# Local attention layers: the second half of the query/key turns goes behind the value products, and a row normalisation behind the squares

## The chip, the cores and the metric

The kernel runs on one core of a Trainium2 chip. The metric is the device time of one execution in microseconds (us), from the first to the last instruction of the core with a few microseconds around them. Three executions of the kernel before took 6604.60, 6609.12 and 6607.73 us, with a median of 6607.73 us.

## What is computed

The reference is four transformer layers on one residual stream of 8 batches by 256 tokens by 128 channels in float32. Each layer adds an attention branch and a feed-forward branch to the stream. The change touches one branch only, the feed-forward branch of the third layer, which is itself a small model of DEPTH = 6 layers with local attention (16 heads of 64, windows of 32 tokens that look at their own window and the one before). Cut to what matters:

```python
def attn_layer(x, Wqkv, qs, ksc, Wo):
    q, k, v = heads(x @ Wqkv)                       # 16 heads of 64
    q = l2norm(q) * qs; k = l2norm(k) * ksc
    q = q * cos * scale + rotate_half(q) * sin * scale
    k = k * cos / scale + rotate_half(k) * sin / scale
    out = local_attention(q, k, v)                  # windows of 32, softmax, values
    return out.reshape(b, n, INNER) @ Wo

def ffn_layer(x, g, bln, W1, b1, W2, b2):
    xn = (x - mean) / sqrt(var + 1e-05) * g + bln
    a, gate = split((xn @ W1) + b1)
    return a * gelu(gate) @ W2 + b2

for i in range(DEPTH):                              # 6
    x = attn_layer(shift_tokens(x), Wqkv[i], q_scale[i], k_scale[i], Wo[i]) + x
    x = ffn_layer(shift_tokens(x), ln_g[i], ln_b[i], W1[i], b1[i], W2[i], b2[i]) + x
```

## The kernel before, in words

The program is a row of stages, one after the other. The stage of the change is `local_layers`; in the trace its instructions write and read tiles whose names begin with `l_`. It works through 6 layers of 16 iterations, 96 iterations g in all, one for each layer and batch of 256 tokens. Every engine has its own in-order program, written out by hand, and the engines meet at semaphores: `wait_ge` on one engine against `then_inc` on another. On TensorE (`pe`) a hardware loop runs over g = 0 to 94 (`run`, L864 to L872), and the 96th iteration follows it without prefetching.

An iteration has two halves, o = 0 and o = 1, each with eight heads, and works on three batches at different depths: it attends for half h = 2g + o, projects queries, keys and values for half h + 2, and runs the feed-forward layer of an earlier batch beside them.

TensorE's order in `iteration` (L1206 to L1239) is, for each half:

- `project_rows(h+2, o, 0)` (L1072): queries and keys as rows, two groups of matmuls;
- `scores(h, o)` (L1101): 64 small products, in the trace 128 pairs of a weight load and a matmul;
- `project_rows(h+2, o, 1)` (L1072), then for o = 0 `ups(g)` (L1154, L1159): the "up" half of the feed-forward hidden layer, which is written over the banks that held the gates;
- `project_v` (L1078);
- for o = 0 `output(g)` (L1141), for o = 1 `turn_x` (L1063), `give(g)` (L1186) and `gates(g)` (L1154);
- `turn_probs` (L1113): transposes of the softmax weights; for o = 1 `third_gate(g)` (L1159) behind it;
- `turn_qk(h+1, ...)` (L1087): transposes of the rotated queries and keys of the next half, 16 of 128x128 in four groups of four. Tiles `rot` 0 and 1 are its first eight turns (a = 0), tiles 2 and 3 its last eight (a = 1). They go through the banks `t_p[0]` and `t_p[1]`, which have to be empty again (`t_freed`) before the next group;
- for o = 0 `turn_normed(g)` (L1149), then `weigh(h, o)` (L1128): the values weighed, 64 small products, again 128 pairs.

ScalarE (`act`, L1346 to L1376) goes through an iteration thus: `open_gates(g)` (L1320, L1324), three Gelu activations that read the gates from PSUM and free the banks which `ups` then writes; a table load for Exp and a tiny activation (L1348); then for each half the exponentials (L1285), copies of values, squares (L1267), `move_probs` (L1290), `move_qk` (L1279, four copies from `t_p` into `qk`), for o = 0 `move_normed` (L1302), for o = 1 `normalise_rows(g+1)` (L1313, four Identity activations with scale and offset that produce the rows for the next iteration's `turn_normed`), `move_heads` (L1295). After the halves it takes the squares of the next iteration's first rows (L1267). Its loop turns around behind these.

VectorE rotates the rows (L1402, L1406), masks the scores and finds their maxima (L1435, L1439), multiplies gates and ups (`hide_rows`, L1467), sums squares and exponentials (L1411, L1444) and inverts them. GpSimd adds, normalises and scales (L1000, L1007, L1014, L1020). SyncE issues the transfers.

Four waits matter around the change, each on the left engine:

```python
pe.wait_ge(t_freed[i], fill + a)        # turn_qk: bank copied out by ScalarE
pe.wait_ge(f_freed, 3 * g + 1)          # ups: Gelu has read the gates
pe.wait_ge(g_freed, 2 * g + 1)          # ups: and the third gate
act.wait_ge(heads_filled, 4 * h + 4)    # move_heads: weigh is done
```

Of the kernel before, what the change touches and what calls it, by code (L numbers as in the profile page):

```python
# [28 lines left out]
ACT = mybir.ActivationFunctionType  # L29
AX = mybir.AxisListType.X  # L30

P = 128
# [63 lines left out]
def tile_of(n):  # L96
    return slice(n * P, (n + 1) * P)
# [680 lines left out]
def local_layers(core, name, t, y, base, w, fw, gains):  # L778
# [30 lines left out]
    with ExitStack() as ctx:  # L809
# [64 lines left out]
        with nc.Block() as block:  # L874
# [183 lines left out]
            def _(pe):  # L1058
# [22 lines left out]
                def turn_qk(u, s, fill):  # L1081
                    for a in range(2):
                        for i in range(2):
                            pe.wait_ge(rot_ready, 4 * u + 2 * a + i + 1)
                            pe.wait_ge(t_freed[i], fill + a)
                            for n in range(4):
                                last = nc.tensor.transpose(t_p[i][:, tile_of(n)], rot[s][2 * a + i][:, tile_of(n)],  # L1087
                                                           core.ident[:])
                            last.then_inc(t_filled[i], 2)
# [100 lines left out]
                def start():  # L1190
# [9 lines left out]
                    turn_qk(0, 0, 2)  # L1200
# [7 lines left out]
                def iteration(g, last=False):  # L1208
                    for o in range(2):
# [25 lines left out]
                        if more:  # L1235
                            turn_qk(h + 1, 1 - o, turned + 1)
                        if o == 0:
                            turn_normed(g)
                        weigh(h, o, turned)  # L1239

# [15 lines left out]
            def _(act):  # L1256
# [18 lines left out]
                def move_qk(o, fill):  # L1275
                    for a in range(2):
                        for i in range(2):
                            act.wait_ge(t_filled[i], 2 * (fill + a + 1))
                            nc.scalar.activation(qk[o][:, :, 2 * a:2 * a + 2, W + i * P:W + (i + 1) * P],  # L1279
                                                 t_p[i][:].rearrange("p (n h s) -> p n h s", n=2, h=2), ACT.Copy)\  # L1280
                                .then_inc(t_freed[i], 1)
# [45 lines left out]
                def start():  # L1327
# [14 lines left out]
                    move_qk(0, 2)  # L1342
                    move_x(1, 1)

                def iteration(g, last=False, squared_next=True):
# [3 lines left out]
                    for o in range(2):  # L1349
# [17 lines left out]
                        if o == 0 or not last:  # L1367
                            move_qk(1 - o, turned + 1)
                        if o == 0:
                            move_normed(g)  # L1370
                        else:
                            normalise_rows(g + 1)
                        move_heads(h, o)
                    if not last and squared_next:
                        square(2 * g + 4, 0, 0)
                        square(2 * g + 4, 0, 1)  # L1376

# [1213 lines left out]
```

## Time and profile before

| what | value |
|---|---|
| median of three executions | 6607.73 us |
| lowest and highest of the three | 6604.60, 6609.12 us |
| profiled execution: span from first to last instruction | 6601.2 us |
| median less that span | 6.5 us |
| TensorE busy | 5949.6 us, 90% of the span |
| VectorE busy | 4789.0 us, 73% |
| ScalarE busy | 4065.0 us, 62% |
| GpSimd busy | 2856.5 us, 43% |
| mean granted TensorE clock | 0.972 of full speed |

The profiled execution is recorded by its span alone; its time with what lies around the span is taken as the median's. The page of the profile gives busy time by engine, the span in 40 slices, and groups of instructions by source line. "Busy" of TensorE (PE) is modelled from pipelined matmuls, so it is close to full whenever the engine has work queued, and its idle time is what is to be read. PEld is the weight load of TensorE, which runs beside the matmuls. In a row of the timeline stand the start in us, the busy time in us, engine, line, operation, output and inputs, the number of instructions merged, and in brackets the engine's idle time before them with what ended it; "issue" there means that no release was found, as in a sequencer's own work or a wait that this profile does not resolve.

### The profile page before, as it was taken

Reading aid. Unit: us, or ns where it says so; the run is one execution under the profiler, and the core shown is the slowest. Engines: PE = TensorE matmul, PEld = TensorE weight load, DVE = VectorE, ACT = ScalarE, POOL = GpSimd, SP = SyncE. Lnnn points to the kernel's source line nnn. Section 1 sums busy time; section 2 is a strip of 40 time slices with the busy share of each in tenths; the row PEclk is TensorE's granted clock in tenths of the full one; section 3 lists DMA queues with packets and bytes.
Section 4 is the critical chain, followed back from the end, with each engine's and each line's share of the span. In section 5 each row is a group of like instructions: output and inputs, shape, how many; then the busy total and the mean of one; then the engine's idle time right before and its main releaser. Section 6 shows DMA issues by size and latency. Waiting matters only on the chain. (4 is left out here: it accounts for less than half of the span.)

```text
span 6601.2 us, 218185 instructions
## 1 busy us (share of the span) xinstructions
PE 5949.6 (90%) x78558; PEld 4221.8 (64%) x78558; DVE 4789.0 (73%) x13795; ACT 4065.0 (62%) x10042; POOL 2856.5 (43%) x2915
## 2 busy tenths in 40 slices
PE   6999987888998899999999999999999999599898
PEld 4666665666665566666666666666666666477675
DVE  4555535555665788888888888888888888478287
ACT  4777645777323566666666666666666666366365
POOL 0000010000000577777777777777777777230120
PEclk9999988999999999999999999999999999699899
DMA  1000000000001343343334334333433433010310
GB/s 35 27 27 26 22 29 28 29 29 29 13 10 45 86 107 98 85 118 91 94 94 108 97 86 118 91 94 92 111 96 87 118 91 95 25 40 15 97 34 23
DMA packets 297443, 435.36 MB, mean 66 GB/s; under 512 B 56750, under 2 KB 139966, under 8 KB 296318
## 3 DMA queue, kind: packets, MB, share of 16 engines
q1 hardware_dynamic: 280958, 405.64, 23.3%
q0 software_dynamic: 7936, 24.28, 1.2%
q10 hardware_dynamic: 8448, 4.20, 0.2%
q8 instruction: 51, 0.84, 0.1%
q14 instruction: 50, 0.41, 0.0%
HBM read 256.81 MB, written 111.28 MB: 56 GB/s over the span
## 5 line engine op out<-in xcount | busy, mean ns | idle before, releaser
L1000 POOL TENSOR_TENSOR l_rot<-l_rot,l_by_sin 128x512 f32<-128x512 f32 x768 | 961.5, 1273 | 126.4 <-DVE l_by_sin L1406 126.4
L1007 POOL TENSOR_TENSOR l_rot<-l_rot,l_norms 128x512 f32<-128x512 f32 x768 | 786.3, 1055 | 454.9 <-DVE l_norms L1427 454.9
L1072 PE MATMUL bank<-w_w,l_x 128*128 (+1 forms) x1536 | 811.0, 637 | 86.7 <-issue 56.5
L1402 DVE TENSOR_TENSOR l_rot<-bank,l_cos 128x512 f32<-128x512 f32 x768 | 519.9, 677 | 350.3 <-ACT l_squares L1267 349.0
L402 POOL DMA_DIRECT2D a_w<-in_a x23 | 13.1, 568 | 1478.0 <-PE bank L514 1354.9
L1285 ACT ACTIVATE l_probs<-l_probs 128x512 f32<-128x512 f32 x384 | 241.1, 628 | 587.8 <-POOL l_probs L1014 587.8
L601 ACT ACTIVATE a_probs<-bank,a_neg_max 128x256 f32<-128x256 f32 x780 | 362.5, 475 | 270.8 <-DVE a_neg_max L712 270.8
L1267 ACT ACTIVATE l_squares<-bank 128x512 f32<-128x512 f32 x768 | 458.5, 597 | 108.1 <-PE bank L1072 97.9
L1406 DVE TENSOR_TENSOR l_by_sin<-bank,l_sin 128x512 f32<-128x512 f32 x768 | 522.8, 681 | 0.9 <-POOL l_rot L1000 0.9
L1087 PE MATMUL bank<-ident,l_rot 128*128 128x128 f32 x3072 | 467.7, 281 | 52.0 <-ACT l_probs_t L1290 24.1
L494 PE MATMUL bank<-ident,a_probs 128*128 128x128 f32 x2352 | 372.3, 281 | 148.9 <-DVE a_probs L722 148.9
L1279 ACT ACTIVATE l_qk<-bank 128x512 f32<-128x512 f32 x768 | 448.6, 597 | 91.5 <-PE bank L1087 89.5
L1020 POOL TENSOR_TENSOR l_probs<-l_probs,l_inverse 128x512 f32<-128x512 f32 x384 | 409.6, 1087 | 210.5 <-DVE l_inverse L1446 210.5
L1072 PEld LDWEIGHTS bank<-w_w,l_x 128*128 128x128 f32 x1536 | 248.8, 191 | 374.8 <-issue 369.6
L1411 DVE TENSOR_REDUCE l_square_sums<-l_squares 128x8 f32<-128x512 f32 x768 | 487.3, 676 | 0.0
L1087 PEld LDWEIGHTS bank<-ident,l_rot 128*128 128x128 f32 x3072 | 329.3, 140 | 190.8 <-ACT l_qk L1279 72.2
L712 DVE TENSOR_REDUCE a_neg_max<-bank 128x1 f32<-128x256 f32 x780 | 282.9, 418 | 224.0 <-PE bank L486 215.9
L589 ACT ACTIVATE a_probs_t<-bank 128x512 f32<-128x512 f32 (+1 forms) x656 | 362.6, 565 | 122.8 <-PE bank L494 122.8
L486 PE MATMUL bank<-a_qk 64*128 64x256 f32 (+2 forms) x2660 | 421.9, 382 | 4.2 <-DVE a_qk L664 3.5
L1014 POOL TENSOR_TENSOR l_probs<-l_probs,l_best 128x512 f32<-128x512 f32 x384 | 396.4, 1042 | 43.9 <-DVE l_best L1439 42.2
L465 PE MATMUL bank<-a_x,a_w 128*128 128x256 f32 x1248 | 358.3, 411 | 61.8 <-DMA a_w<-in_a 60.8
L1141 PEld LDWEIGHTS bank<-w_w,l_heads_t 128*128 128x128 f32 x3104 | 356.6, 193 | 84.8 <-issue 84.6
(267 smaller groups left out, 13957.0 us busy)
## 6 DMA issues: line engine op xcount, KB each, us to landing
l_v<-l_values SPq DMA_DIRECT2D x768, 256.0 KB, 4.8
l_values<-l_v_rows SPq DMA_DIRECT2D x192, 512.0 KB, 2.8
a_x<-normed_t SPq DMA_DIRECT2D x320, 128.0 KB, 2.0
l_stage_rows<-inner SPq DMA_DIRECT2D x98, 128.0 KB, 4.5
w_w<-in_w SPq DMA_DIRECT2D x6, 2048.0 KB, 10.3
l_shifted_half<-inner SPq DMA_DIRECT2D x98, 63.5 KB
f_w<-in_f SPq DMA_DIRECT2D x9, 514.5 KB, 3.3
a_w<-in_a POOLq DMA_DIRECT2D x18, 256.0 KB, 2.9
```

The costliest lines, as they stand in the source:

```text
L486: last = nc.tensor.matmul(bank[:, t * SEQ + k0:t * SEQ + k1], queries, qk[p % 2][rows_of_head, keys_at + k0:keys_at + k1], start=True, sto ...
L1000: nc.gpsimd.tensor_tensor(rot[s][n][:], rot[s][n][:], by_sin[n % 2][:], ALU.add).then_inc(summed, 1)
L1007: nc.gpsimd.tensor_tensor(mine, mine, along(norms[s][:, 8 * n:8 * n + 8], HD), ALU.mult)\
L1014: nc.gpsimd.tensor_tensor(mine, mine, along(best[:, e, :], HD), ALU.subtract).then_inc(shifted, 1)
L1020: nc.gpsimd.tensor_tensor(mine, mine, along(inverse[:, e, :], HD), ALU.mult).then_inc(probs_ready, 1)
L1072: nc.tensor.matmul(rows_p[i][:], x[:, tile_of(i)], layer_w(layer, quad * QUAD, QUAD), start=True, stop=True).then_inc(rows_filled, 1)
L1087: last = nc.tensor.transpose(t_p[i][:, tile_of(n)], rot[s][2 * a + i][:, tile_of(n)], core.ident[:])
L1267: nc.scalar.activation(squares[i][:], rows_p[i][:], ACT.Square).then_inc(squared, 1)
L1279: nc.scalar.activation(qk[o][:, :, 2 * a:2 * a + 2, W + i * P:W + (i + 1) * P], t_p[i][:].rearrange("p (n h s) -> p n h s", n=2, h=2), ACT ...
L1402: nc.vector.tensor_tensor(rot[s][2 * a + i][:], rows_p[i][:], cos[:, i, :], ALU.mult)
L1406: nc.vector.tensor_tensor(dst, src[:, :, ::-1, :], table, ALU.mult).then_inc(sin_done, 1)
L1411: nc.vector.tensor_reduce(square_sums[:, 8 * n:8 * n + 8], squares[i][:].rearrange("p (h d) -> p h d", d=HD), AX, ALU.add)\
```

## The change

`turn_qk` and `move_qk` take one half (a = 0 or 1) per call. On TensorE the turns of a = 1 are made behind `weigh`, no longer ahead of it. On ScalarE the copies of a = 1 are made behind `move_heads`, and `normalise_rows(g + 1)` goes from its place ahead of `move_heads` in the second half to the end of the iteration, behind the two squares. No instruction is added or taken away, and VectorE, GpSimd and SyncE keep their programs.

```diff
--- before.py
+++ after.py
@@ -1078,15 +1078,14 @@
                         nc.tensor.matmul(t_p[i][:], x[:, tile_of(i)], layer_w(layer, wv_at + o * QUAD, QUAD), start=True,
                                          stop=True).then_inc(t_filled[i], 2)
 
-                def turn_qk(u, s, fill):
-                    for a in range(2):
-                        for i in range(2):
-                            pe.wait_ge(rot_ready, 4 * u + 2 * a + i + 1)
-                            pe.wait_ge(t_freed[i], fill + a)
-                            for n in range(4):
-                                last = nc.tensor.transpose(t_p[i][:, tile_of(n)], rot[s][2 * a + i][:, tile_of(n)],
-                                                           core.ident[:])
-                            last.then_inc(t_filled[i], 2)
+                def turn_qk(u, s, fill, a):
+                    for i in range(2):
+                        pe.wait_ge(rot_ready, 4 * u + 2 * a + i + 1)
+                        pe.wait_ge(t_freed[i], fill + a)
+                        for n in range(4):
+                            last = nc.tensor.transpose(t_p[i][:, tile_of(n)], rot[s][2 * a + i][:, tile_of(n)],
+                                                       core.ident[:])
+                        last.then_inc(t_filled[i], 2)
 
                 def scores(h, o):
                     for i in range(2):
@@ -1197,7 +1196,8 @@
                     project_rows(1, 1, 0, 0)
                     project_rows(1, 1, 1, 0)
                     project_v(1, 1, 0)
-                    turn_qk(0, 0, 2)
+                    turn_qk(0, 0, 2, 0)
+                    turn_qk(0, 0, 2, 1)
                     pe.wait_ge(x_moved, 1)
                     turn_x(1, 0)
                     pe.wait_ge(tables_ready, 1)
@@ -1233,10 +1233,12 @@
                         if o == 1:
                             third_gate(g)
                         if more:
-                            turn_qk(h + 1, 1 - o, turned + 1)
+                            turn_qk(h + 1, 1 - o, turned + 1, 0)
                         if o == 0:
                             turn_normed(g)
                         weigh(h, o, turned)
+                        if more:
+                            turn_qk(h + 1, 1 - o, turned + 1, 1)
 
                 def finish():
                     for g in range(LAST + 1, LAST + 3):
@@ -1272,13 +1274,12 @@
                         reached(act, v_stored, u * DMA)
                     nc.scalar.activation(v_rows[:, i, :], t_p[i][:], ACT.Copy).then_inc(t_freed[i], 1)
 
-                def move_qk(o, fill):
-                    for a in range(2):
-                        for i in range(2):
-                            act.wait_ge(t_filled[i], 2 * (fill + a + 1))
-                            nc.scalar.activation(qk[o][:, :, 2 * a:2 * a + 2, W + i * P:W + (i + 1) * P],
-                                                 t_p[i][:].rearrange("p (n h s) -> p n h s", n=2, h=2), ACT.Copy)\
-                                .then_inc(t_freed[i], 1)
+                def move_qk(o, fill, a):
+                    for i in range(2):
+                        act.wait_ge(t_filled[i], 2 * (fill + a + 1))
+                        nc.scalar.activation(qk[o][:, :, 2 * a:2 * a + 2, W + i * P:W + (i + 1) * P],
+                                             t_p[i][:].rearrange("p (n h s) -> p n h s", n=2, h=2), ACT.Copy)\
+                            .then_inc(t_freed[i], 1)
 
                 def exps(h, e):
                     act.wait_ge(shifted, 2 * h + e + 1)
@@ -1339,7 +1340,8 @@
                         square(1, 1, i)
                     for i in range(2):
                         move_v(1, i, 1)
-                    move_qk(0, 2)
+                    move_qk(0, 2, 0)
+                    move_qk(0, 2, 1)
                     move_x(1, 1)
 
                 def iteration(g, last=False, squared_next=True):
@@ -1365,15 +1367,16 @@
                             square(h + 2, 1, 1)
                         move_probs(turned)
                         if o == 0 or not last:
-                            move_qk(1 - o, turned + 1)
+                            move_qk(1 - o, turned + 1, 0)
                         if o == 0:
                             move_normed(g)
-                        else:
-                            normalise_rows(g + 1)
                         move_heads(h, o)
+                        if o == 0 or not last:
+                            move_qk(1 - o, turned + 1, 1)
                     if not last and squared_next:
                         square(2 * g + 4, 0, 0)
                         square(2 * g + 4, 0, 1)
+                    normalise_rows(g + 1)
 
                 def finish():
                     for g in range(LAST + 1, LAST + 3):
```

On TensorE, at the end of an iteration's second half (`bank` is a PSUM bank, `l_rot_0` to `l_rot_3` the four tiles of rotated queries and keys, L869 the loop), the kernel before has:

```order
L1159 MATMUL bank<-l_normed_t,w_f 128x256
...
L1087 MATMUL bank<-ident,l_rot_0 128x128 x4
L1087 MATMUL bank<-ident,l_rot_1 128x128 x4
L1084 REGISTER_ALU
L1085 REGISTER_ALU
L1087 MATMUL bank<-ident,l_rot_2 128x128 x4
L1084 REGISTER_ALU
L1087 MATMUL bank<-ident,l_rot_3 128x128 x4
L1120 ISA
L1128 MATMUL bank<-l_probs_t,l_v 64x32 x64
L869 REGISTER_ALU
L869 COMPARE_AND_BRANCH
```

and the changed kernel:

```order
L1158 MATMUL bank<-l_normed_t,w_f 128x256
...
L1086 MATMUL bank<-ident,l_rot_0 128x128 x4
L1086 MATMUL bank<-ident,l_rot_1 128x128 x4
L1119 ISA
L1127 MATMUL bank<-l_probs_t,l_v 64x32 x64
L1083 REGISTER_ALU
L1084 REGISTER_ALU
L1086 MATMUL bank<-ident,l_rot_2 128x128 x4
L1083 REGISTER_ALU
L1086 MATMUL bank<-ident,l_rot_3 128x128 x4
L869 REGISTER_ALU
L869 COMPARE_AND_BRANCH
```

The last eight turns (`l_rot_2`, `l_rot_3`) now stand between the 64 products with `l_v` and the loop's branch; the two register instructions of their waits went with them.

On ScalarE, from the end of the second half through the loop's branch into the next iteration's Gelu (`l_gate`), the kernel before has:

```order
L1279 ACTIVATE l_qk<-bank 128x2x2x128 x2
...
L1279 ACTIVATE l_qk<-bank 128x2x2x128 x2
...
L1313 ACTIVATE l_normed_rows<-inner,l_offset,l_rstd 128x64
L1313 ACTIVATE l_normed_rows<-l_shifted_half,l_offset,l_rstd 128x64
...
L1295 ACTIVATE l_heads_t<-bank 128x4x128 x2
...
L1267 ACTIVATE l_squares<-bank 128x512
...
L1267 ACTIVATE l_squares<-bank 128x512
...
L1390 COMPARE_AND_BRANCH
L1320 ACT_TABLE_LOAD
L1320 ACTIVATE l_gate<-bank,w_f 128x256 x2
L1324 ACTIVATE l_gate<-bank,w_f 128x256
```

and the changed kernel:

```order
L1280 ACTIVATE l_qk<-bank 128x2x2x128 x2
...
L1296 ACTIVATE l_heads_t<-bank 128x4x128 x2
...
L1280 ACTIVATE l_qk<-bank 128x2x2x128 x2
...
L1269 ACTIVATE l_squares<-bank 128x512
...
L1269 ACTIVATE l_squares<-bank 128x512
...
L1314 ACTIVATE l_normed_rows<-inner,l_offset,l_rstd 128x64
L1314 ACTIVATE l_normed_rows<-l_shifted_half,l_offset,l_rstd 128x64
...
L1393 COMPARE_AND_BRANCH
L1321 ACT_TABLE_LOAD
L1321 ACTIVATE l_gate<-bank,w_f 128x256 x2
L1325 ACTIVATE l_gate<-bank,w_f 128x256
```

The four `l_normed_rows` moved from ahead of `l_heads_t` to between the last squares and the table load of the next iteration's Gelu; two copies to `l_qk` moved from ahead of `l_heads_t` to behind it.

## Rows read from the trace of the kernel before

**Rows 1.** Busy time by stretch: the two halves of one iteration (engine, busy us, instructions).

```profile
core 0: us, PE busy (x) PEld busy (x) DVE busy (x) ACT busy (x) POOL busy (x), PEclk, DMA share, GB/s
3069.67:3088.07 18.40, 17.89 (x332) 12.82 (x332) 15.65 (x38) 12.83 (x23) 14.27 (x14) 1.00 0.37 93
3088.07:3105.50 17.43, 15.72 (x320) 10.62 (x313) 14.84 (x37) 11.55 (x23) 13.31 (x15) 1.00 0.37 94
```

**Rows 2.** Groups by line, TensorE, 3000 to 5000 us.

```profile
line engine op names shapes xcount | busy us, mean ns | idle before us <-releasers
L1072 PE MATMUL bank<-w_w,l_x 128*128 x884 | 463.5, 633 | 45.2 <-issue 33.3 <-DVE l_by_sin L1406 9.4
...
L1087 PE MATMUL bank<-ident,l_rot 128*128 128x128 f32 x1776 | 270.6, 282 | 29.8 <-ACT l_probs_t L1290 14.0 <-ACT l_qk L1279 5.6
...
L1154 PE MATMUL bank<-l_normed_t,w_f 128*128 128x256 f32 x444 | 119.5, 392 | 36.2 <-issue 36.2
```

**Rows 3.** Timeline of TensorE, one iteration from 3069.67 to 3105.50 us.

```profile
3069.67 1.98 PE L1072 MATMUL bank<-w_w,l_x 128*128 x4 [0.59 <-issue]
...
3075.10 1.03 PE L1154 MATMUL bank<-l_normed_t,w_f 128*128 128x256 f32 x4
...
3082.02 1.04 PE L1113 MATMUL bank<-ident,l_probs 128*128 128x128 f32 x8
3083.31 2.62 PE L1087 MATMUL bank<-ident,l_rot 128*128 128x128 f32 x16 [0.25 <-ACT l_probs_t L1290]
3085.76 0.38 PE L1149 MATMUL bank<-ident,l_normed_rows 128*128 128x128 f32 x2
3086.08 2.07 PE L1128 MATMUL bank<-l_probs_t,l_v 64*64 64x32 f32 x128
3088.07 1.99 PE L1072 MATMUL bank<-w_w,l_x 128*128 x4
...
3097.61 1.10 PE L1154 MATMUL bank<-l_normed_t,w_f 128*128 128x256 f32 x4 [0.66 <-issue]
...
3100.37 1.14 PE L1087 MATMUL bank<-ident,l_rot 128*128 128x128 f32 x8
3101.65 1.25 PE L1087 MATMUL bank<-ident,l_rot 128*128 128x128 f32 x8 [0.15 <-ACT l_qk L1279]
3102.84 2.07 PE L1128 MATMUL bank<-l_probs_t,l_v 64*64 64x32 f32 x128
3105.50 1.98 PE L1072 MATMUL bank<-w_w,l_x 128*128 x4 [0.59 <-issue]
```

**Rows 4.** Waits of the weight loads, 3000 to 5000 us.

```profile
PEld bank L1154 <- ACT l_gate L1324: 22.1, 53, 0.4
```

**Rows 5.** Timeline of ScalarE, from the turns' copies to the next gates.

```profile
3066.52 1.20 ACT L1279 ACTIVATE l_qk<-bank 128x512 f32<-128x512 f32 x2 [0.21 <-PE bank L1087]
3067.68 0.44 ACT L1313 ACTIVATE l_normed_rows<-inner,l_offset,l_rstd 128x64 f32 x1
...
3068.68 0.42 ACT L1313 ACTIVATE l_normed_rows<-l_shifted_half,l_offset,l_rstd 128x64 f32<-128x64 f32 x1
3069.23 1.08 ACT L1295 ACTIVATE l_heads_t<-bank 128x512 f32<-128x512 f32 x2
...
3071.69 0.60 ACT L1267 ACTIVATE l_squares<-bank 128x512 f32<-128x512 f32 x1 [0.18 <-PE bank L1072]
3072.30 1.28 ACT L1320 ACT_TABLE_LOAD   x1
...
3074.33 0.47 ACT L1324 ACTIVATE l_gate<-bank,w_f 128x256 f32<-128x256 f32 x1
```

**Rows 6.** Timeline of ScalarE, where the first half passes into the second.

```profile
3088.29 1.09 ACT L1295 ACTIVATE l_heads_t<-bank 128x512 f32<-128x512 f32 x2 [1.23 <-PE bank L1128]
3089.32 0.60 ACT L1267 ACTIVATE l_squares<-bank 128x512 f32<-128x512 f32 x1
```

**Rows 7.** Busy time by stretch: another stage, whose loop ends with eight 128x128 matmuls.

```profile
1800.00:1850.00 50.00, 50.00 (x230) 31.62 (x230) 33.27 (x98) 11.34 (x19) 0.00 (x0) 1.00 0.04 12
```

**Rows 8.** Timeline of VectorE and GpSimd, first half.

```profile
3076.58 1.26 DVE L1467 SCALAR_TENSOR_TENSOR l_hidden<-bank,w_f,l_gate 128x256 f32<-128x256 f32 x3
...
3079.93 2.04 POOL L1020 TENSOR_TENSOR l_probs<-l_probs,l_inverse 128x512 f32<-128x512 f32 x2 [1.06 <-DVE l_inverse L1446]
```

## Prediction

> **What bounds the kernel now.** I first read busy time by stretch, for the two halves of one iteration that looks like its neighbours [rows 1]: 18.40 and 17.43 us, 35.83 together. TensorE is busy for 17.89 and 15.72 of it at full granted clock, VectorE for 15.65 and 14.84, ScalarE for 12.83 and 11.55, GpSimd for 14.27 and 13.31. So the first half is TensorE almost without a gap, and the second has 1.7 us of gaps. The stage runs this pattern 95 times.
>
> Then the groups of TensorE, for their idle time [rows 2]. 2000 us hold some 55.8 iterations (2000 / 35.83), so 45.2 us ahead of L1072 is 0.8 each, 36.2 ahead of L1154 0.65, 29.8 ahead of the turns L1087 0.53. The timeline of one iteration puts them in place [rows 3]: 0.59 at the iteration's start, where TensorE comes out of 128 tiny products and turns its loop around; 0.25 ahead of the first turns of each first half, which wait for the weights' copies; 0.15 and a little more around the turns of a = 1, which wait for ScalarE to copy a = 0 out of the same two banks; 0.66 ahead of the gates at 3097.61, which wait for a copy that hangs on the exponentials. The change reaches for the first and the third of these.
>
> Last, what ScalarE does for TensorE at the iteration's end, and whether it has time there. The weight loads of L1154 wait for `l_gate` L1324, 22.1 us in 53 cases [rows 4]: once per iteration `ups` starts the moment the third Gelu is done. The timeline says so to the hundredth: that Gelu ends at 3074.33 + 0.47 = 3074.80 [rows 5], `ups` begins its products at 3075.10 [rows 3]. TensorE loses nothing there now, since its row products end just then, but there is **no slack**. This is the wait I hold for decisive.
>
> **The change part by part**, per iteration.
>
> *Turns of a = 1, first half.* Eight turns without a wait take 1.14 us (the row at 3100.37 [rows 3]). Before: first turn 3083.31, next half's products 3088.07, 4.76 us. After: 1.14 for eight turns, 0.32 for `turn_normed` (3085.76 to 3086.08), 1.99 for `weigh` (3086.08 to 3088.07), 1.14 for the last eight, which find their banks copied long ago: 4.59. Gain 0.17.
>
> *The same, second half.* Before: first turn 3100.37, `weigh` at 3102.84, 2.47 us for the turns. After: 2 x 1.14 = 2.28. Gain 0.19.
>
> *The end of the loop.* The gap of 0.59 stands behind products of 16 ns each (2.07 us / 128); ahead of the same kind of products at 3088.07, where no loop turns, there is no gap [rows 3]. So it is the sequencer's work at the branch, and nothing is queued to cover it. Now eight turns of 0.14 us stand last, 1.14 us of queued work. The nearest row for what that hides is another stage whose loop ends with eight 128x128 matmuls: 50.00 of 50.00 us busy across more than one turn of the loop [rows 7]. Bounds: nothing hidden, 0; all hidden, 0.59. I take 0.59, by that row. The Trainium skill (Runtime: NRT & Kernel Launch, section Instruction fetch mechanics) says that a taken branch to a target outside the two pages of instructions held makes the sequencer fetch before it goes on; this body is much longer than that other stage's, and if the gap is such a fetch it may outlast the cover. No row here shows a fetch; with the gap kept the gain is 0, a rival below.
>
> *ScalarE's copies of a = 1.* They move behind `move_heads`. With T the end of `weigh`, the heads' copies start at T + 0.22 (3088.29 against 3088.07 [rows 3, 6]) and the next instruction 1.03 later (3089.32); two `l_qk` copies take 1.16 more (3066.52 to 3067.68 [rows 5]): T + 2.41. The next half starts on TensorE at T + 1.14, so the first square starts 1.27 behind it, where it was 1.25 (3089.32 - 3088.07). From that square hang the rotation, the scores' maxima, the exponentials and the gates of the second half. Cost 0.02 to 0.1; I take 0.05. The scores want the copies at 1.9 us behind the half's start and have them at 1.3: nothing.
>
> *The four normalising rows.* Before, they ran in ScalarE's idle time while `weigh` was at work: from 3067.68 to 3068.68 + 0.42 = 3069.10, the heads' copies at 3069.23 [rows 5]; free. Now they stand between the second square, which ends at 3072.29, and the table load, which started at 3072.30. Nothing covers them: square, rows, table load, three Gelus, `ups` are one chain. Their length is 1.42 us alone, and at least 1.34 (four steps of a third of 1.00) if the first starts under the square's tail. So the third Gelu ends 1.34 to 1.42 later, and `ups` starts at 3076.5 instead of 3075.10. Does TensorE gain ground before that? Its start moves ahead by the gap that goes, but the second square waits for its products (0.18 in [rows 5]) and moves with it, so the chain is counted from the same start. **Cost 1.40**, between 1.34 and 1.45.
>
> *What is late next.* Queued behind `ups` on TensorE is everything: `project_v`, `output`, the weights' turns. VectorE's `l_hidden` begins at 3076.58; the ups' products now end about 3077.5, so it is 1.0 late, and so are the sums, the inverses and GpSimd's L1020, done at 3079.93 + 2.04 + 1.0 = 3083.0 [rows 8]. TensorE wants the last of these at 3082.02 + 0.6 + 1.4 = 3084.0 [rows 3]: 1.0 us of room, no further wait. ScalarE's exponentials waited for GpSimd anyway and have it still. The normalised rows are wanted by `turn_normed` some ten us later: nothing. No transfer or queue is passed.
>
> Sum: 1.40 + 0.05 - 0.17 - 0.19 - 0.59 = **+0.50 us** per iteration, x 95 = +47 us on a span of 6601.2, that is 6648.7. The median of the runs lies 6.5 above the span, so **6655 us**.
>
> **The rivals.**
>
> *The loop's gap stays* (by the page above, or because the branch is not reached before the turns are done). Sum +1.09, x 95 = +104: 6711 us. For it, the body's length; against it, [rows 7] and the missing gap at 3088.07. Chance 0.13.
>
> *Faster: the Gelu chain has more room than I see.* The mechanism: the four rows overlap with the table load or with the branch, or `ups` has been waiting for something else that ends at the same moment, so the moved rows cost TensorE little, while both gains stand. It decides where the delay of `ups` falls under 0.90 us (0.17 + 0.19 + 0.59 - 0.05). Fully hidden: -0.90 x 95 = -86, 6522 us. For it: "issue" is all that the profile names at several of TensorE's waits, and TensorE shows no idle time at `ups` today. Against: 53 named waits [rows 4], and a table load that starts 0.01 us behind the square [rows 5], so it passes nothing by. Chance 0.10.
>
> *No difference.* The delay of `ups` comes out at 0.8 to 1.0 because the products ahead of it were themselves held up by the banks that VectorE frees. Within 13 us of 6608. Chance 0.07. A difference of 0.2%, 13 us, is about what a measurement of this kernel can tell from none.
>
> *The change does not do what it says*: the order of instructions on both engines shows that it does; no chance kept.
>
> **How the numbers follow.** My forecast has 0.70, with its own range 6630 to 6690 (+0.25 to +0.85 per iteration: part of the gap, 1.2 to 1.45 for the rows). Slower by over 0.2% also holds in the first rival: 0.83. Faster 0.10, no difference 0.07. The range goes from 6622, just above no difference, to 6718, which takes in the kept gap; what lies outside is the faster case, the equal one and a small rest.
>
> **What would show it.** In the changed kernel's profile: idle time of some 1.4 us on TensorE ahead of L1154, named after `l_gate`, once per iteration, the iteration 36.3 us long; the table load of the Gelu starting 1.4 us later behind the squares; no gap ahead of the first L1072; turns of a = 1 without a wait for `l_qk`. I am wrong if `ups` starts within 0.9 us of where it did, counted from the iteration's start; if the 0.59 gap is still there, the second figure holds.

## The result and the profile after

The changed kernel takes 6554.49 us (median of four executions, 6552.06 to 6564.45), the kernel before beside it 6607.04. The ratio is 0.9929, with a 95% interval of 0.9917 to 0.9941: **faster by 52.6 us**. Forecast were 6655 us and a slowdown, with a range of 6622 to 6718. The prediction is wrong in sign.

The page of the profile, its first line:

```profile
span 6562.8 us, 218185 instructions
```

TensorE is busy for 5912.4 us of it (90%), VectorE for 4796.3, ScalarE for 4019.2 and GpSimd for 2856.9.

The span here is 38 us shorter than before's, the medians differ by 53; the profiled execution (6564.45 us) is the longest of its four. The length of the local layers is a steadier measure. ScalarE's tiny Exp activation runs once in each of the 96 iterations. Its rows, by tile (minimum, median and maximum in ns, first and last start in us), before and then after:

```profile
L1348 ACT ACTIVATE l_warm<-ones x96: 202/203/206, 2205.2 to 5636.2; 128x1 f32<-128x1 f32 x96
```

```profile
L1350 ACT ACTIVATE l_warm<-ones x96: 202/203/204, 2201.6 to 5583.7; 128x1 f32<-128x1 f32 x96
```

From first to last that is 3431.0 us before and 3382.1 after, 48.9 less, over 95 iterations 0.51 each. So the effect is in the loop; in these two executions what lies ahead of it is 3.6 us shorter and what lies behind it 14.1 longer, which the change hardly touches. The two halves of one iteration, busy time by stretch (the second half of the iteration before it stands first; columns as in [rows 1]):

```profile
2998.67:3015.12 16.45, 15.38 (x314) 10.53 (x313) 14.03 (x32) 9.60 (x19) 13.74 (x16) 1.00 0.41 100
3015.12:3033.95 18.83, 17.76 (x333) 13.03 (x333) 16.58 (x43) 14.29 (x28) 13.85 (x13) 1.00 0.39 91
```

The first half went from 18.40 us to 18.83, the second from 17.43 to 16.45; together 35.83 became 35.28. I had forecast 19.63 and 16.70. Signs and places are right in both halves; the sum is not. The idle time of TensorE by line, against [rows 2]:

```profile
L1072 PE MATMUL bank<-w_w,l_x 128*128 x902 | 468.8, 627 | 36.3 <-DVE l_by_sin L1409 29.0
L1086 PE MATMUL bank<-ident,l_rot 128*128 128x128 f32 x1792 | 253.8, 280 | 14.1 <-ACT l_probs_t L1291 14.1
...
L1153 PE MATMUL bank<-l_normed_t,w_f 128*128 128x256 f32 x448 | 127.2, 407 | 66.2 <-issue 36.9 <-ACT l_gate L1325 29.3
```

The 33.3 us of "issue" at L1072 are gone, and so is every wait for `l_qk` at the turns. In return there are 29.3 us of idle time at L1153 named after the third Gelu, which is the wait forecast, and a wait that was not forecast: 29.0 us at L1072 for VectorE's `l_by_sin`, where there were 9.4. The timeline of TensorE, from the second half's turns on, answers to [rows 3]:

```profile
3010.98 1.14 PE L1086 MATMUL bank<-ident,l_rot 128*128 128x128 f32 x8
3012.04 2.07 PE L1127 MATMUL bank<-l_probs_t,l_v 64*64 64x32 f32 x128
3014.04 1.09 PE L1086 MATMUL bank<-ident,l_rot 128*128 128x128 f32 x8
3015.12 1.98 PE L1072 MATMUL bank<-w_w,l_x 128*128 x4
...
3018.98 2.18 PE L1072 MATMUL bank<-w_w,l_x 128*128 x4 [0.29 <-DVE l_by_sin L1409]
3021.69 1.13 PE L1153 MATMUL bank<-l_normed_t,w_f 128*128 128x256 f32 x4 [0.53 <-ACT l_gate L1325]
...
3024.81 3.73 PE L1140 MATMUL bank<-w_w,l_heads_t 128*128 x32
...
3029.67 1.21 PE L1086 MATMUL bank<-ident,l_rot 128*128 128x128 f32 x8 [0.25 <-ACT l_probs_t L1291]
...
3033.03 1.09 PE L1086 MATMUL bank<-ident,l_rot 128*128 128x128 f32 x8
3033.95 1.88 PE L1072 MATMUL bank<-w_w,l_x 128*128 x4
```

And the chain on ScalarE that ends in the gates, against [rows 5]:

```profile
3017.14 0.60 ACT L1269 ACTIVATE l_squares<-bank 128x512 f32<-128x512 f32 x1 [0.18 <-PE bank L1072]
...
3018.70 0.43 ACT L1314 ACTIVATE l_normed_rows<-l_shifted_half,l_offset,l_rstd 128x64 f32<-128x64 f32 x1
3019.14 1.28 ACT L1321 ACT_TABLE_LOAD   x1
...
3021.16 0.47 ACT L1325 ACTIVATE l_gate<-bank,w_f 128x256 f32<-128x256 f32 x1
```

Counted from the iteration's first product at 3015.12, the third Gelu ends at 6.51 us (3021.16 + 0.47), where it was 5.13 [rows 3, 5]: 1.38 later, as forecast. But `ups` starts 1.14 later, at 6.57 for 5.43, and from there to the next half it is quicker than I had worked out. The experiments take this apart.

### The profile page after: what moved, and what is told of

Same layout as the page of the kernel before. It is cut to its first block and busy times, and to the rows that moved or that the text cites. A ratio compares the mean times of both kernels' runs of the same rounds, so it can differ in the third digit from the quotient of the medians.

```text
span 6562.8 us, 218185 instructions
## 1 busy us (share of the span) xinstructions
PE 5912.4 (90%) x78558; PEld 4238.6 (65%) x78558; DVE 4796.3 (73%) x13795; ACT 4019.2 (61%) x10042; POOL 2856.9 (44%) x2915
## 5 line engine op out<-in xcount | busy, mean ns | idle before, releaser
L1072 PE MATMUL bank<-w_w,l_x 128*128 (+1 forms) x1536 | 803.0, 630 | 68.9 <-DVE l_by_sin L1409 54.2
L1072 PEld LDWEIGHTS bank<-w_w,l_x 128*128 128x128 f32 x1536 | 248.9, 191 | 366.0 <-issue 364.7
L1280 ACT ACTIVATE l_qk<-bank 128x512 f32<-128x512 f32 x768 | 429.6, 604 | 51.3 <-PE bank L1086 51.3
L1086 PE MATMUL bank<-ident,l_rot 128*128 128x128 f32 x3072 | 436.2, 280 | 24.9 <-ACT l_probs_t L1291 24.2
L722 DVE TENSOR_SCALAR a_probs<-a_probs,a_inverse 128x256 f32<-128x256 f32 (+1 forms) x1330 | 392.4, 338 | 23.3
L1127 PE MATMUL bank<-l_probs_t,l_v 64*64 64x32 f32 x24576 | 398.9, 220 | 1.0 <-issue 1.0
```

What stands on the lines that cost most here:

```text
L1072: nc.tensor.matmul(rows_p[i][:], x[:, tile_of(i)], layer_w(layer, quad * QUAD, QUAD), start=True, stop=True).then_inc(rows_filled, 1)
L1127: ins = nc.tensor.matmul(s_p[i][HD * e:HD * (e + 1), at:at + W], v[keys, j, head * HD:(head + 1) * HD], probs_t[e][keys, at:at + W], start ...
```

## The experiments

All times are medians; "per iteration" is a difference to the kernel before, over 95 iterations. P stands for the start of an iteration's first products on TensorE (L1072). In the expectations of e1 to e4, theory A is my reading of the two traces and B the arithmetic of the prediction; from e5 on, each expectation says what its theories stand for.

**e4: the turns of a = 1 behind `weigh` in the first half only.** The rows stay where they were, and so do the second half's turns. (The cut is TensorE's side, against the kernel before; ScalarE's copies follow it.)

```diff
-                            turn_qk(h + 1, 1 - o, turned + 1)
+                            turn_qk(h + 1, 1 - o, turned + 1, 0)
+                            if o == 1:
+                                turn_qk(h + 1, 1 - o, turned + 1, 1)
...
                         weigh(h, o, turned)
+                        if o == 0:
+                            turn_qk(h + 1, 1 - o, turned + 1, 1)
```

> As e1, but the turns of a = 1 go behind weigh in the first half only, so that the loop still ends with weigh's small products. Theory A: -0.3 to -0.48 per iteration, 6561 to 6578 us, the gap of 0.59 ahead of the first products still there, and the second half worth 0.8 to 1.0 per iteration in the difference to e1. Theory B (the prediction's term): -0.17 per iteration, 6591 us.

Measured: 6555.13 us, ratio 0.9927 [0.9913, 0.9941], -0.48 per iteration. Timeline of TensorE in e4:

```profile
3017.78 1.98 PE L1072 MATMUL bank<-w_w,l_x 128*128 x4 [0.64 <-issue]
...
3034.74 1.09 PE L1086 MATMUL bank<-ident,l_rot 128*128 128x128 f32 x8
3035.67 1.88 PE L1072 MATMUL bank<-w_w,l_x 128*128 x4
```

The gap ahead of P is still there (0.64), and the last eight turns take 0.93 us from start to start (3034.74 to 3035.67), not 1.14. That is the step that I mis-sized. The 1.14 in [rows 3] is the busy time of a merged group, and 0.16 of the 1.09 here lies under the next instruction. In the chain only the distance between starts counts. The move is therefore worth 0.48 in this half, not 0.17.

**e1: turns in both halves, the rows still ahead of `move_heads`.**

```diff
                         if o == 0:
                             move_normed(g)
+                        else:
+                            normalise_rows(g + 1)
                         move_heads(h, o)
                         if o == 0 or not last:
                             move_qk(1 - o, turned + 1, 1)
...
-                    normalise_rows(g + 1)
```

(against the changed kernel)

> Only the turns and copies of a = 1 go behind weigh and move_heads; the normalising rows stay ahead of move_heads. Theory A (read from the trace of after: the turns give 0.48 us in the first half and 0.99 in the second, the rows behind the squares cost 1.14 less what output waits anyway): an iteration 34.2 to 34.5 us long, 6450 to 6510 us, the upper end if GpSimd's chain to turn_probs becomes the bound. Theory B (the terms of the prediction, -0.90 per iteration without the rows): 6521 us. Theory C (the rows behind the squares are themselves of use): slower than after, over 6555 us.

Measured: 6503.20 us, ratio 0.9851 [0.9836, 0.9866], -1.03 per iteration; faster than the changed kernel by 51 us. Theory C falls: the rows behind the squares only cost. Theory B's time (6521) falls too, by 18 us. Against e4 the second half brings 0.55, where its own rows promise 0.99 (first turn to P 5.13 before, 3015.12 - 3010.98 = 4.14 after). The rest goes at the head of the next iteration. Timeline of TensorE in e1:

```profile
3006.91 1.98 PE L1072 MATMUL bank<-w_w,l_x 128*128 x4
...
3010.73 2.18 PE L1072 MATMUL bank<-w_w,l_x 128*128 x4 [0.32 <-DVE l_by_sin L1410]
3012.75 1.03 PE L1153 MATMUL bank<-l_normed_t,w_f 128*128 128x256 f32 x4
```

`ups` starts at P + 5.84, not P + 5.43, and the products before it wait for VectorE. What VectorE does there, in the kernel before and then in the changed kernel, which has the same wait as e1:

```profile
3071.54 0.69 DVE L1402 TENSOR_TENSOR l_rot<-bank,l_cos 128x512 f32<-128x512 f32 x1 [1.24 <-ACT l_squares L1267]
```

```profile
3016.55 0.19 DVE L1430 SCALAR_TENSOR_TENSOR l_norms<-l_step,l_norms 128x32 f32<-128x32 f32 x1
3017.43 0.69 DVE L1405 TENSOR_TENSOR l_rot<-bank,l_cos 128x512 f32<-128x512 f32 x1 [0.69 <-ACT l_squares L1269]
```

In the changed kernel the square ends at 3016.36 + 0.60 = 3016.96 on ScalarE, yet the rotation starts at 3017.43, 0.47 later. It starts 0.69 us behind the last tiny operation of the norm factors, and between these two VectorE's own loop turns around. Before, TensorE's gap made P so late that this didn't show: the square ended at 3070.91 + 0.60 = 3071.51 and the rotation followed 0.03 later. The profile names the square in both. That it is the loop's turn is so far a reading; e8 and e9 test it.

**e2: only the four rows moved; the turns as before.**

```diff
-                        else:
-                            normalise_rows(g + 1)
                         move_heads(h, o)
                     if not last and squared_next:
                         square(2 * g + 4, 0, 0)
                         square(2 * g + 4, 0, 1)
+                    normalise_rows(g + 1)
```

> Only normalise_rows goes behind the squares; the turns stay as before. Theory A (ups had 0.24 us of room, and output waits for hide_rows, which hides part of the rest): ups 1.14 later, output 1.0 later, +0.9 per iteration, about 6693 us. Theory B (no room: the whole 1.40 us reaches TensorE): about 6740 us. Theory C (moving the rows costs nothing): 6607 us.

Measured: 6693.04 us, ratio 1.0136 [1.0121, 1.0152], +0.97 per iteration. Timeline of TensorE in e2:

```profile
3011.10 1.98 PE L1072 MATMUL bank<-w_w,l_x 128*128 x4 [0.59 <-issue]
...
3017.67 1.13 PE L1154 MATMUL bank<-l_normed_t,w_f 128*128 128x256 f32 x4 [0.98 <-ACT l_gate L1324]
...
3020.78 3.73 PE L1141 MATMUL bank<-w_w,l_heads_t 128*128 x32
```

`ups` at P + 6.57, 1.14 late; `output` at P + 9.68, 1.00 late (8.68 in [rows 3]). Theory A had 6693.

**e3: only the second pair of rows moved.** The call is split in two: `normalise_rows(g + 1, (0,))` ahead of `move_heads`, `normalise_rows(g + 1, (1,))` behind the squares.

> As the kernel before, but only the second pair of the four normalising rows goes behind the squares (0.7 us). Theory A: ups 0.46 later, output 0.2 to 0.33 later, +20 to +31 us, 6627 to 6638 us. Theory B (no room): +0.70 per iteration, 6674 us.

Measured: 6619.71 us, ratio 1.0025 [1.0015, 1.0034], +0.20 per iteration, a little under theory A's span. Timeline of TensorE in e3:

```profile
3032.60 1.98 PE L1072 MATMUL bank<-w_w,l_x 128*128 x4 [0.64 <-issue]
...
3038.44 1.13 PE L1154 MATMUL bank<-l_normed_t,w_f 128*128 128x256 f32 x4 [0.25 <-ACT l_gate L1326]
...
3041.56 3.62 PE L1141 MATMUL bank<-w_w,l_heads_t 128*128 x31
```

0.7 us of work on ScalarE makes `ups` 0.41 late (P + 5.84) and `output` 0.28 (P + 8.96). So with e2: of a delay d of the Gelu chain, `ups` sees d - 0.25 or so. The 0.30 us between the third Gelu's end and the first product of `ups` in [rows 3, 5] was not the way of a semaphore: in the changed kernel it is 0.06. TensorE was simply still at its row products. "No slack" was wrong by a quarter of a microsecond.

**e6 and e7: two tiny memsets ahead of `hide_rows`**, in the kernel before and in the changed one.

```diff
                         if o == 0:
+                            for m in spare:
+                                nc.vector.memset(m[:], 0.0)
                             hide_rows(g)
```

> The kernel before, with two tiny memsets on VectorE (some 0.2 us each) ahead of the first half's hide_rows. Theory A (output waits for hide_rows, a wait that the profile calls issue): output starts 0.3 to 0.45 later, +28 to +43 us, 6630 to 6645 us. Theory B (output's 0.23 us gap is the sequencer's own): at most +5 us, 6607 us.

> The kernel after, with the same two memsets. Theory A (there hide_rows waits for the ups by 0.31 us and output for project_v's products, with 0.18 us of room): 0 to +5 us, 6552 to 6560 us. Theory B (VectorE's time counts one for one): +30 us or more, 6585 us.

Measured: 6607.04 us (1.0004 [0.9995, 1.0013]) and 6554.74 us (0.9928 [0.9914, 0.9941]). Neither says anything: in e6's trace both memsets together show 0.07 us and lie beside the first `l_hidden`. They were repeated with a real delay.

**e11 and e12: a memset of 128x448 instead**, before and after.

```diff
                         if o == 0:
+                            nc.vector.memset(spare[:], 0.0)
                             hide_rows(g)
```

> The kernel before, with a memset of 128x448 (about 0.4 us) on VectorE ahead of the first half's hide_rows; the two tiny memsets of e6 took 0.07 us together and delayed it by nothing. Theory A (output waits for hide_rows): output 0.4 later, +38 us, 6642 us. Theory B (output's 0.23 us gap is the sequencer's own): within 8 us of 6605.

> The kernel after with the same memset. Theory A (hide_rows waits 0.3 us for the ups there, and output has 0.18 us of room behind project_v): 0 to +6 us, 6553 to 6561 us. Theory B of e11 with VectorE's time as a bound of its own: +35 us or more.

Measured: e11 6632.00 us, ratio 1.0043 [1.0029, 1.0056], +0.28 per iteration; e12 6553.94 us, 0.9925 [0.9912, 0.9939], no change against the changed kernel. VectorE, then TensorE, in e11:

```profile
3007.08 0.43 DVE L1527 MEMSET l_spare<- 128x448 f32 x1
3007.43 1.14 DVE L1467 SCALAR_TENSOR_TENSOR l_hidden<-bank,w_f,l_gate 128x256 f32<-128x256 f32 x3
```

```profile
3000.05 1.98 PE L1072 MATMUL bank<-w_w,l_x 128*128 x4 [0.64 <-issue]
...
3009.06 3.83 PE L1141 MATMUL bank<-w_w,l_heads_t 128*128 x32 [0.40 <-issue]
```

`hide_rows` ends at P + 8.52 (it was P + 8.17), and `output` starts at P + 9.01 for P + 8.68: 0.33 for 0.35. So TensorE's 0.40 of "issue" is a wait for VectorE: `output` waits in the code for the semaphore `g_freed`, which `hide_rows` raises. In the kernel before that wait is there too: `project_v` to `output` takes 1.95 us from start to start, and 1.72 in the changed kernel. It lies in the "issue" of the weight loads ahead of `output`, 48.6 us between 3000 and 5000 us before and 26.7 after.

In the changed kernel `output` comes later anyway and finds `hide_rows` done, so part of the Gelu's delay is absorbed there, and in e12 the added 0.4 us of VectorE vanishes. This is the second thing that I missed: from `ups` to `output` 3.25 us before (3075.10 to 3078.35), 3.12 after, and from `output` to the turns 4.96 and 4.86. (A group of products that has waited shows 0.10 more: `output` 3.83 in e11, 3.73 in e2; `ups` 1.13 for 1.03.)

**e5: the rows behind the next iteration's Gelus and the Exp warm-up**, where ScalarE waits for GpSimd; turns as in the changed kernel.

```diff
                     nc.scalar.activation(warm[:], core.ones[:, 0:1], ACT.Exp)
+                    normalise_rows(g)
...
-                    normalise_rows(g + 1)
+                    if last:
+                        normalise_rows(g + 1)
```

> As after, but the four normalising rows stand behind the next iteration's Gelus and the warm-up of Exp, where ScalarE waited 2.5 us for GpSimd in e1. Theory A (what the rows cost in after is only their place in the chain to ups; 1.42 us fit into that wait): as e1, 6497 to 6510 us. Theory C (they cost something wherever they stand, by ScalarE's load or by a late turn_normed): 6520 us or more.

Measured: 6498.26 us, ratio 0.9841 [0.9828, 0.9854]; e1 within the interval. Neither place costs anything that can be measured; the one in the changed kernel is the only one of the three that does.

**e8: VectorE's loop written out three times**, on top of e1 (the last layer's loop likewise).

```diff
-                    with dve.Fori(0, NB - 1) as m:
-                        iteration(NB * L + m)
+                    with dve.Fori(0, 5) as m:
+                        for k in range(3):
+                            iteration(NB * L + 3 * m + k)
```

> As e1, with VectorE's loop of 15 iterations turned into 5 turns of 3 written out, so that 10 of 16 turns go. Theory A (in e1 the first rotation waits for the turn of VectorE's own loop, 0.69 us behind its last tiny operation, and holds row products and ups 0.41 us): -0.41 x 95 x 10/16 = -24 us, 6479 us, and the first rotation right behind its square in two iterations of three. Theory B (the 0.69 us is a semaphore's way or the chain of tiny operations itself): as e1, 6503 us.

Measured: 6697.02 us, ratio 1.0141 [1.0125, 1.0156], 194 us slower than e1. Both theories missed the time. VectorE's instructions are the same in number (13795 in both pages), and no other engine's program was touched. TensorE in e8, the row products of an iteration in which VectorE's loop turns, then the first products and `ups` of a later one in which it doesn't:

```profile
3022.82 3.42 PE L1072 MATMUL bank<-w_w,l_x 128*128 x4 [6.06 <-DVE l_by_sin L1410]
...
3054.70 1.98 PE L1072 MATMUL bank<-w_w,l_x 128*128 x4
...
3060.13 1.03 PE L1153 MATMUL bank<-l_normed_t,w_f 128*128 128x256 f32 x4
```

VectorE's waits between 3000 and 5000 us (total, times, longest):

```profile
DVE l_rot L1406 <- issue: 106.3, 17, 7.6
```

VectorE's first rotation in that later iteration stands behind the same tiny operations as in e1, but behind no turn of the loop:

```profile
3056.57 0.69 DVE L1406 TENSOR_TENSOR l_rot<-bank,l_cos 128x512 f32<-128x512 f32 x1 [0.28 <-ACT l_squares L1269]
```

It starts 1.87 us behind P, just as in the kernel before (3071.54 - 3069.67), where e1 has 2.27, and `ups` is back at P + 5.43: theory A's mechanism holds. Where it turns, VectorE stands for up to 7.6 us, and TensorE behind it for 6.06. The body of the loop is three times as long. With the body of one iteration the turn shows 0.69.

What fills the 6 us has a trace of its own in the page's list of transfer queues, where two queues carry instructions (packets, MB, share). The queue that differs, in e1 and then in e8:

```profile
q14 instruction: 50, 0.41, 0.0%
```

```profile
q14 instruction: 198, 1.62, 0.1%
```

The other one has 51 packets in both. So the longer body fetched 148 packets, 1.21 MB, more, over some 30 turns. The Trainium skill (Runtime: NRT & Kernel Launch, Instruction fetch mechanics) says that a taken branch out of the pages held stops the sequencer for a fetch; the trace agrees, with 148 more packets of instructions and 17 stalls of 6.3 us in the mean. The pages of the profiles also say what the short turns are not: the kernel before, the changed one and e1 all show 51 and 50 packets in the whole execution. That is fewer on either queue than the 95 iterations of the loops, so on these counts neither VectorE's 0.69 nor TensorE's 0.59 is a fetch at every turn. In the prediction I had weighed that rule for TensorE's gap.

The stall has a second price. After it, TensorE's granted clock is down (the column behind GpSimd's):

```profile
3022.00:3026.00 4.00, 3.19 (x4) 1.44 (x5) 3.93 (x7) 0.00 (x0) 3.35 (x3) 0.53 0.00 0
```

0.53 is about the lower of the clock's two levels, 1.2 GHz, and what the engine did before was to stand idle for 6.06 us. The four row products behind it take 3.25 us to `ups` (3022.82 to 3026.07), where e1 takes 2.02. By the distances between Exp warm-ups, 28 iterations outside the changes of layer are long, with a mean of 41.9 us, and the short ones have 34.6: some 7.4 us a turn, of which about 1.2 is the slower clock.

**e9: VectorE's loop turned around behind long operations**, on top of e5. The norm factors of the second half's rows are made at the top of the next iteration, the same instructions in the same order.

```diff
                 def iteration(g, last=False):
+                    norm_factors(2 * g + 1, 1)
                     for o in range(2):
...
                             sum_squares(h + 2, 1)
-                            norm_factors(h + 2, o)
+                            if o == 0:
+                                norm_factors(h + 2, o)
```

> As e5, with VectorE's loop turned around behind the two 0.64 us sums of squares: the norm factors of the second half's rows are made at the top of the next iteration, the same instructions in the same order. Theory A (VectorE's loop turn behind its tiny operations holds the first rotation, row products and ups by 0.41 us): -0.41 x 95 = -39 us against e5, 6459 us. Theory B (the 0.69 us is the chain of tiny operations or the square itself): as e5, 6498 us.

Measured: 6472.28 us, ratio 0.9801 [0.9788, 0.9814], 26 us under e5 where 39 were expected. TensorE in e9, then VectorE where its loop turns:

```profile
3007.32 0.66 PE L1086 MATMUL bank<-ident,l_rot 128*128 128x128 f32 x4
...
3008.60 0.38 PE L1148 MATMUL bank<-ident,l_normed_rows 128*128 128x128 f32 x2
...
3028.37 1.98 PE L1072 MATMUL bank<-w_w,l_x 128*128 x4
...
3033.80 1.03 PE L1153 MATMUL bank<-l_normed_t,w_f 128*128 128x256 f32 x4
```

```profile
3025.96 1.27 DVE L1415 TENSOR_REDUCE l_square_sums<-l_squares 128x8 f32<-128x512 f32 x2
3027.27 0.43 DVE L1424 TENSOR_SCALAR l_minus_half_x<-l_square_sums 128x32 f32<-128x32 f32 x1
```

VectorE's turn, now between these two rows, shows 0.04 us, and `ups` is at P + 5.43, so the 0.41 at `ups` is regained in full. Little of it reaches the iteration, which is 34.65 us long for 34.78 in e5 (medians of the distance between Exp warm-ups). The first eight turns of the first half take 1.28 from start to start (3007.32 to 3008.60) for 1.05; the profile names ScalarE's copies of the softmax weights as what they wait for. The gates of the second half wait 0.87 for 0.66. That the ring over the exponentials, VectorE and GpSimd is now the bound is my reading; no run tests it. Of the 25 us by which the loop is shorter in the two profiled executions, 15 lie in the five iterations with a change of layer, which e10 explains. This is the fastest version of the study, 2.0% under the kernel before.

**e10: the same on top of the changed kernel.**

> As after, with the same change of VectorE's loop. Theory A (in after the gates' chain over the normalising rows ends 0.67 us later than VectorE's, so ups doesn't gain): 6548 to 6556 us. Theory B (VectorE's turn counts there too): 6515 us.

Measured: 6538.71 us, ratio 0.9898 [0.9883, 0.9914], 16 us under the changed kernel; neither theory. The ordinary iteration is 35.30 us long in the median of both, as theory A says: the Gelu chain ends later than VectorE's. The one with a change of layer is 37.13 (warm-ups at 2738.15 and 2775.28) for 40.45 (2735.48 and 2775.93), and there are five of these: 17 us, the whole gain. VectorE builds its tables there, and the norm factors no longer stand ahead of them. TensorE at this place, in e10 and then in the changed kernel:

```profile
2736.18 2.18 PE L1072 MATMUL bank<-w_w,l_x 128*128 x4 [2.33 <-DVE l_by_sin L1409]
2738.20 1.03 PE L1153 MATMUL bank<-l_normed_t,w_f 128*128 128x256 f32 x4
```

```profile
2735.22 3.78 PE L1072 MATMUL bank<-w_w,l_x 128*128 x4 [4.05 <-DVE l_by_sin L1409]
2738.79 1.71 PE L1153 MATMUL bank<-l_normed_t,w_f 128*128 128x256 f32 x4
```

TensorE waits 2.33 us for the first rotations instead of 4.05. Behind 2.33 its granted clock stays at 1.00 (2738 to 2743 us); behind 4.05 it is 0.50, the lower level (2735 to 2740), and the products take 3.57 us from start to start where e10 takes 2.02. So the 3.3 us are, to a tenth, a wait 1.72 shorter and 1.55 that the slower clock no longer costs.

## Why the prediction was wrong

The forecast was +0.50 us per iteration and the measured change is -0.56. The steps that failed are the 1.14 us for eight turns without a wait, which hid about half of the 1.06 between the two, and the delay of `ups` of 1.40, taken without slack and passed on whole, which makes up the other half. The account, with what the rows show, in us per iteration. The places are distances between starts on TensorE.

| term | forecast | measured | |
|---|---|---|---|
| P to `ups` | +1.40 | +1.14 | 5.43 to 6.57; a quarter of room |
| `ups` to first turn | 0 | -0.23 | 8.21 to 7.98; `output` had waited for `hide_rows` |
| turns to the second half | -0.17 | -0.48 | 4.76 to 4.28; e4 |
| second half to its turns | +0.05 | 0.00 | 12.30 both times |
| turns to P, with the loop's gap | -0.78 | -0.99 | 5.13 to 4.14 |
| sum | +0.50 | -0.56 | iteration 35.83 to 35.28 |

**Turns.** The step "eight turns without a wait take 1.14 us" failed. They take 1.05 and 0.92 in the first half and 1.06 and 1.08 in the second. I took a group's busy time for its step. Over two halves that hid 0.45 of gain; another 0.07 is `weigh` with the gap behind it, 2.66 us before (3102.84 to 3105.50) and 2.00 after, where I had taken off 0.59. Together that is 0.52, half of the whole miss. The measure to use stood in the same rows: the 16 turns of the first half take 2.45 us from start to start, waits included (3083.31 to 3085.76), and show 2.62 busy.

**The Gelu chain.** The mechanism held as forecast: the table load starts right behind the rows, the Gelu ends 1.38 later, `ups` waits for it by name, and e2 shows that moving the rows alone is a loss of 92 us. Its price was too high by 0.26 at `ups` and by 0.23 behind it. The step "no slack" failed: 0.30 us lay between the Gelu's end and the first product of `ups`, and about a quarter of a microsecond of that was room. So did the step by which everything behind `ups` came as late as `ups` itself: I never asked what `output` waits for.

**The loop's gap.** It is gone, as [rows 7] had it: no idle time ahead of P in the changed kernel. The rival in which it stays did not come true.

**What I asked about the next in line.** I looked at GpSimd's weights and found room, rightly. I didn't ask what the gap had covered on the other engines' loops. VectorE's own turn was under it and makes `ups` 0.41 late in e1. The third rival named products held by banks that VectorE frees, without a size; such a wait is there (0.29 at 3018.98), but it doesn't set `ups`. In the changed kernel that stall is hidden in turn, since `ups` waits longer for the Gelu; so it changed neither sum, but it is why the rows cost 0.97 alone (e2 against before) but some 0.54 on top of the turns (the changed kernel against e1).

**The range.** It rested on one sign. Gains of 0.95 stood against a cost of 1.45, each from several readings good to one or two tenths, and the rival with the other sign had 0.10. Its point of decision, a delay of `ups` under 0.90, was computed with the same wrong gains; with the measured ones (0.48 + 0.99 + 0.23) it lies at 1.70, above the delay that I forecast. The rival had the sign right and the quarter of room, but `ups` came 1.14 late, outside its condition; what it lacked were the larger gains. I had also put 6.5 us around the span; the changed kernel's profiled execution has 1.65, too little to matter.

The change as a whole is two: the turns bring 98 us (e1; what VectorE's turn takes is already off), and the rows' new place loses 51 of them again.

## What to carry to other kernels

Price a removed wait by the distance between the starts of its neighbours, not by the busy time of a merged group, and where gains and costs nearly cancel, hold both signs for likely. When an engine's idle time goes, list what the other engines did under it: here a loop turned unseen behind queued long operations and showed behind tiny ones. Writing out a loop's body is not free either: three times the length cost 194 us (e8). A step that has to go somewhere belongs in a wait of its own engine (e1, e5), not, as here, between the last input and a table load on which another engine waits.

## What was unexpected of the hardware

VectorE needs 0.69 us from its last 0.19 us operation through its loop's turn to the next one, and 0.04 where two 0.64 us reductions stand ahead of the turn (e9). With a body three times as long the same turn cost up to 7.6 us, 17 times in 2000 us, with 148 more packets on an instruction queue (e8). A stall of 4.05 or 6.06 us left TensorE at a granted clock of 0.50 and 0.53 for the products behind it, one of 2.33 us at 1.00. Two waits that mattered are not in the profile under their own name: "issue" for `output` behind `hide_rows` (e11), and the square for VectorE's loop turn (e1). Two memsets of 128x2 on VectorE show 0.07 us together (e6).
